# A two-layer cross-attention and RWKV kernel on eight cores: TensorE's order in the scan phase, the gate's mixes in two row quarters, the order of the last statistics

## The chip, the cores and the metric

The kernel runs on the 8 cores of one Trainium2 chip. Every core works on 4 of the 32 samples and talks to no other core. The metric is the device time in microseconds (us) of the slowest core.

## The reference, cut to what matters

```python
# layer 0: cross-attention over 64 tokens, 8 heads, with a residual
out0 = input + Wo @ softmax(q k^T) v
# layer 1: RWKV block, C = 256 channels, 32 heads of S = 8
xa = ln(x);  sx = shift(xa) - xa
t = tanh((xa + sx * maa_x) @ maa_w1).reshape(B, L, 5, 32)
mw, mk, mv, mr, mg = einsum('blfd,fdc->blfc', t, maa_w2)
xw, xk, xv, xr, xg = xa + sx * (maa_* + m*)            # "mixes"
w = exp(-exp(time_decay + tanh(xw @ decay_w1) @ decay_w2))
r, k, v = xr @ Wr.T, xk @ Wk.T, xv @ Wv.T;  g = silu(xg @ Wg.T)
# per token:  a = k v^T;  out = r (faaaa * a + s);  s = a + w * s
y = groupnorm(outs);  x = x + (y * g) @ Wo.T
xc = ln(x); sxc = shift(xc) - xc
rr = sigmoid((xc + sxc * fmaa_r) @ fWr.T)
kk = square(relu((xc + sxc * fmaa_k) @ fWk.T))
x = x + rr * (kk @ fWv.T)
```

## The kernel before, in words

Each engine has its own list of instructions, written out by hand, and runs it in order; semaphores join the lists. Layer 0 (`attention`) takes about the first 62 us and isn't touched. Then `rwkv` runs: the mixes and first products (62 to 78 us), the scan phase (78 to 97 us), group norm and output product (97 to 102 us), and the channel-mixing tail (102 to 112 us).

**The scan phase** has `NS` = 16 steps n: 8 key positions t for each of two channel tiles c (n 0 to 7 is tile 0, n 8 to 15 is tile 1). A step needs these things:
- TensorE spreads v over the rows of the heads: `spread_v(at)` makes the spread of step `SPREADS[at]`, with `SPREADS = [0, 1, 3, 2, 4, 6, 5, 7, 9, 8, 10, 12, 11, 13, 14, 15]`, into one of two PSUM banks in turn, so that it must wait until the spread before the last has been taken (`wait_spread_taken`).
- VectorE multiplies the spread by k (L1065) and runs the scan (L1074). For the steps 3, 6, 9 and 12 the product is GpSimd's: ScalarE copies the spread to SBUF (`copy_spread`, L1213) and GpSimd multiplies (L954).
- GpSimd multiplies r by the state (L975), for all steps but 15, whose product is VectorE's (L1054).
- TensorE sums these products by groups of four (`sum_rs`, L1393), group g at loop turn 4g + 6, the last group after the loop.

Between the steps each engine does other work, set by a table `BETWEEN`. TensorE's loop at turn n issues `spread_v(n + 2)`, then `BETWEEN[n]`, then a `sum_rs` if one is due. TensorE's entries of before: turn 1 the product k of tile 1 (L1280, as all `project` calls), 2 `mix_g` (L1303), 3 v of tile 1, 4 the decay of tile 1 (L1348), 5 r of tile 1, 7 and 9 `sum_ruk` (L1357), 10 `add_own(0)` (L1399), 12 and 13 the gate products. After the loop come `variance(0)` (L1411), `add_own(1)`, the last `sum_rs`, `variance(1)` and `variance(2)`. Both `sum_ruk` write bank 7, so the second waits for VectorE's `own_part(0)` (L1041), which reads the first.

VectorE has between its steps `ruk` (L1034: r, k and a vector, after steps 2 and 7), the mix differences of g (L1002, after steps 4 and 5), and `own_part` after 9 and 12. GpSimd has the two additions `add_token_g` (L960) ahead of its products of steps 7 and 8. ScalarE takes products out of PSUM in this order: v 0, decay 0, r 0, copy 3, k 1, v 1, copy 6, decay 1, r 1, copy 9, copy 12, then the two tanh of the gate (L1217), `square(0)` (L1236), the load of the table of ln and exp (L1248), `group_rstd(0)` (L1241, L1244), `square(1)`, `square(2)` and the last two `group_rstd`.

**The mix of the gate** has 32 rows of contraction: `low2` and `maa_w2g` lie on partitions 0 to 31, and two matmuls, one for each channel tile, use the same rows of TensorE's array. A float32 matmul of the program is two matmul instructions in the trace.

**The tail**: VectorE adds the residual of each half (L1113), takes its statistics (L172, L174) and normalises (L187), TensorE turns the result (L195) after some matmuls on zeros that keep its clock (L147), ScalarE (L1258) and VectorE (L1125) apply weight and bias, VectorE takes differences (L1136) and mixes (L981), TensorE does key (L1465), receptance (L1472) and value (L1479), ScalarE relu (L1271) and tanh (L1274), VectorE squares (L1153).

Of the kernel before, what the change touches and what calls it, by code (L numbers as in the profile page):

```python
# [20 lines left out]
P = 128  # L21
# [20 lines left out]
FIELDS0 = [("block", P), ("gamma", 1), ("beta", 1), ("wq", HP * CC), ("wk", HP * CC), ("bq", 2 * HP),  # L42
           ("wv", HP * CC), ("wo", HP * CC), ("bv", HP), ("bo", 1), ("ident", P)]
FIELDS = [*[(n, CT) for n in VECTORS],
          ("maa_w1", CT * MAA * MD), ("maa_w2", C), ("maa_w2g", C), ("decay_w1", CT * DD), ("decay_w2", C),
          *[(n, CT * C) for n in SQUARES],
          ("ones8", P), ("mean8", P), ("centre8", P), ("spread", HS * P), ("gather", 2 * 32)]

# [101 lines left out]
class Norm:  # L150


    def __init__(self, sb, sem, name):
# [13 lines left out]
        self.state_in = sem("state_in_" + name)  # L167
        self.diff_done = sem("diff_done_" + name)

    def moments(self, nc, dve, X, j):  # L170

        nc.vector.bn_stats(self.stat[:, j, :], X[:, j, :]).then_inc(self.stats_done, 1)  # L172
        dve.wait_ge(self.stats_done, j + 1)
        nc.vector.bn_aggr(self.mom[:, j, :], self.stat[:, j, :]).then_inc(self.moments_done, 1)  # L174

    def inverse_std(self, nc, act, eps, j):

# [65 lines left out]
def low_products(nc, pe, shared, pair, low_banks):  # L243

    maa_w1 = shared.par("maa_w1", CT)
    for bank, cols in zip(low_banks, (slice(0, P), slice(P, P + MD))):
        for ci in range(CT):
            pe.wait_ge(shared.low_input, CT * pair + ci + 1)
            ins = nc.tensor.matmul(bank, maa_w1[:, ci, cols], shared.xx[:, ci, pair * P:(pair + 1) * P],
                                   start=ci == 0, stop=ci == CT - 1)  # L250
        ins.then_inc(shared.low_product, 1)
# [559 lines left out]
def low_banks_of(shared, pair):  # L811

    first, second = ((2, 3), (7, 6))[pair]
    return shared.banks[first][:, 0:P], shared.banks[second][0:MD, T:T + P]


def rwkv(nc, sb, sem, shared, dram):
# [13 lines left out]
    vec = {n: par(n) for n in VECTORS}  # L831

    low1 = sb("low1", [P, T])
    low2 = sb("low2", [MD, T])
    xj = [sb(f"xj{j}", [P, CT, T]) for j in range(MAA)]
    dh = sb("dh", [P, T])
    we = sb("we", [P, CT, T])
# [106 lines left out]
    def gpsimd(pool):  # L944
        pool.wait_ge(S["mix_difference"], difference_count("r", None, 0))
        x = by_sample(xj[SRC["r"]][:, 0, :])
        nc.gpsimd.tensor_tensor(x, x, N1.xa[:, 0, :, 1:L + 1], ALU.add).then_inc(S["r_mixed"], 1)  # L947

        def products_with_k(n):
            c = STEPS[n][0]  # L950
            at = KV_BY_POOL.index(n)
            pool.wait_ge(S["spread_copied"], at + 1)
            pool.wait_ge(S["k_taken"], c + 1)
            nc.gpsimd.tensor_tensor(a[:, n, :, 1:L], by_sample(spread_copy[:, at % 2, :])[:, :, 0:L - 1],  # L954
                                    by_sample(k[:, c, :])[:, :, 0:L - 1], ALU.mult).then_inc(S["kv_by_pool"], 1)

        def add_token_g(c):
            pool.wait_ge(S["mix_difference"], difference_count("g", None, c))
            x = by_sample(xj[SRC["g"]][:, c, :])
            nc.gpsimd.tensor_tensor(x, x, N1.xa[:, c, :, 1:L + 1], ALU.add).then_inc(S["g_mixed"], 1)  # L960

        for n, (c, t) in enumerate(STEPS):
            if n + 2 in KV_BY_POOL:
                products_with_k(n + 2)
            if n in (7, 8):
                add_token_g(n - 7)
            if n in RS_BY_DVE:
                continue
            pool.wait_ge(S["state_ready"], n + 1)
            if n == 0 or t == 0:  # L970
                pool.wait_ge(S["r_taken"], c + 1)
            if n >= RING:

                pool.wait_ge(S["rs_summed"], GROUP * groups_before(n))
            nc.gpsimd.tensor_tensor(rs[:, n % RING, :], r[:, c, :], s[:, n % RING, :], ALU.mult)\  # L975
                .then_inc(S["rs_by_pool"], 1)

    def vector(dve):
# [111 lines left out]
        for c in range(CT):  # L1090
# [3 lines left out]
        nc.vector.tensor_tensor(x, x, N1.xa[:, 1, :, 1:L + 1], ALU.add).then_inc(S["r_mixed"], 1)  # L1094
        take_k()
        BETWEEN = {2: [lambda: ruk(0)], 4: [lambda: mix_difference("g", 0, None)], 5: [lambda: mix_difference("g", 1, None)],
                   7: [lambda: ruk(1)], 9: [lambda: own_part(0)], 12: [lambda: own_part(1)]}
        for n in range(NS):
            step(n)
            if n in RS_BY_DVE:  # L1100
# [16 lines left out]
        dve.wait_ge(S["residual_added"], 1)  # L1117
        N2.moments(nc, dve, X, 0)
        residual(1)
        N2.normalise(nc, dve, X, 0)  # L1120
        dve.wait_ge(S["residual_added"], 2)
        N2.moments(nc, dve, X, 1)

        dve.wait_ge(N2.turned, 2)
        nc.vector.tensor_scalar(N2.xa[:, 1, PAIR_SAMPLES[0], 1:L + 1], by_sample(turn2[0][1][:, 0:P]),  # L1125
# [48 lines left out]
    def scalar(act):  # L1174
# [86 lines left out]
                .then_inc(N2.affine_done, 1)  # L1261

        N2.inverse_std(nc, act, shared.eps, 0)
        affine(0, 0)
        N2.inverse_std(nc, act, shared.eps, 1)
        for c in range(CT):
            affine(1, c)
        act.preload_act_table(ACT.Tanh)
        for b in range(TT):
            act.wait_ge(S["key_product"], b + 1)  # L1270
            nc.scalar.activation(kk[:, b, :], key_bank[b], ACT.Relu).then_inc(S["key_relu"], 1)  # L1271
        for b in range(TT):
            act.wait_ge(S["receptance_product"], b + 1)
            nc.scalar.activation(rr[:, b, :], receptance_bank[b], ACT.Tanh, scale=0.5)\  # L1274
                .then_inc(S["receptance_tanh"], 1)

    def tensor(pe):
# [21 lines left out]
        def mix_g():  # L1299
            pe.wait_ge(S["low_tanh"], 2 * PAIRS)  # L1300
            pe.wait_ge(S["mix_difference"], difference_count("k", 1))
            for c in range(CT):
                nc.tensor.matmul(g_mix_bank[c], maa_w2g[0:MD, tile(c)], low2[:, :], start=True, stop=True)\  # L1303
                    .then_inc(S["g_mix_product"], 1)

        def project_low_decay(pair):
# [120 lines left out]
        for n in range(VRING):  # L1427
            spread_v(n)
        project("r", 0)
        BETWEEN = {1: [lambda: project("k", 1)], 2: [lambda: mix_g()], 3: [lambda: project("v", 1)],  # L1430
                   4: [lambda: project_decay(1)], 5: [lambda: project("r", 1)], 7: [lambda: sum_ruk(0)],
                   9: [lambda: sum_ruk(1)], 10: [lambda: add_own(0)], 12: [lambda: project_gate(0)],
                   13: [lambda: project_gate(1)]}
        for n in range(NS):
            if n + VRING < NS:
                spread_v(n + VRING)
# [1 line left out]
                between()  # L1438
            if n >= LAG and (n - LAG) % GROUP == GROUP - 1:
                sum_rs((n - LAG) // GROUP)  # L1440
        variance(0)
        add_own(1)
        sum_rs(NS // GROUP - 1)
        variance(1)
        variance(2)
# [105 lines left out]
def pack(inputs):  # L1551

    def l1(name):
        return np.asarray(inputs["L1_xattn_" + name])

    def padded(a):
        full = np.zeros((P, a.shape[1]), a.dtype)
        full[:a.shape[0]] = a
        return full

    f = {"maa_w1": tiles(l1("maa_w1")), "maa_w2": l1("maa_w2")[:4].reshape(P, C), "maa_w2g": padded(l1("maa_w2")[4]),
         "decay_w1": tiles(l1("decay_w1")), "decay_w2": padded(l1("decay_w2")), **constants()}
    order = row_order()
    for name in VECTORS:
        f[name] = l1(name).reshape(CT, P).T
    for name in ("gn_w", "gn_b"):
        f[name] = f[name][order]
    for name in SQUARES:
        f[name] = tiles(l1(name).T)
    f["Wo"] = f["Wo"][order]  # L1570
    f["Wg"] = f["Wg"].reshape(P, CT, CT, P)[:, :, :, order].reshape(P, -1)
    return np.ascontiguousarray(np.concatenate([f[name] for name, _ in FIELDS], 1))
# [26 lines left out]
```

## Time and profile before

| what | us |
|---|---|
| median of 3 runs (116.78 to 121.27) | 121.03 |
| the profiled execution's own time | 116.79 |
| its span, slowest core (all cores 114.2 to 114.8) | 114.8 |
| busy: PE, PEld, DVE, ACT, POOL | 103.8, 67.1, 87.4, 69.4, 45.7 |

The profile is of one execution, on its slowest core, core 7. PE is TensorE's matmul, PEld its weight load, DVE VectorE, ACT ScalarE, POOL GpSimd. The span runs from the first to the last instruction; the execution's own time is 1.99 us more. The granted TensorE clock is 0.997 of full speed or more on every core.

### The profile page before, as it was taken

What the parts mean: (1) busy time and instruction counts of PE and PEld (TensorE: products, weight loads), DVE (VectorE), ACT (ScalarE), POOL (GpSimd) and SP (SyncE); (2) the same over time, 40 slices, a digit from 0 to 9 for tenths busy, and PEclk for the clock granted to TensorE, in tenths of its full rate; (3) what the DMA queues carried; (4) which work ended last, traced back from release to release, by engine and by line L of the source; (5) the groups of instructions that cost most, each with busy time, mean ns of one, the idle gap of its engine ahead of it and who ended that gap; (6) DMA issues with size and microseconds to landing.
All of it is one profiled execution on the core that took longest, in us unless ns stands there. A gap on an engine that the chain in (4) does not pass through costs nothing.

```text
span 114.8 us, 2647 instructions; the slowest of 8 cores (114.2 to 114.8 us)
## 1 busy us (share of the span) xinstructions
PE 103.8 (90%) x934; PEld 67.1 (58%) x934; DVE 87.4 (76%) x216; ACT 69.4 (60%) x214; POOL 45.7 (40%) x93
## 2 busy tenths in 40 slices
PE   5999997999999999999887997989999699699990
PEld 2257755666646665666545654766785465344980
DVE  0337685878787789898686689999979999598852
ACT  3016698889988998899797956152152106823830
POOL 0001066283556656388558000023949995000000
PEclk9999999999999999999999999999999999999999
DMA  2991999800000000000000000000000000000002
GB/s 58 238 185 38 230 352 319 314 12 6 0 3 6 0 0 3 6 0 0 9 0 0 0 6 0 0 0 3 0 0 0 0 6 0 0 0 0 0 0 91
DMA packets 1980, 5.40 MB, mean 47 GB/s; under 512 B 432, under 2 KB 1584, under 8 KB 1840
## 3 DMA queue, kind: packets, MB, share of 16 engines
q1 hardware_dynamic: 1680, 4.91, 15.4%
q10 hardware_dynamic: 288, 0.33, 1.1%
q8 instruction: 7, 0.11, 0.4%
q14 instruction: 5, 0.04, 0.1%
HBM read 4.98 MB, written 0.26 MB: 46 GB/s over the span
## 4 chain that ended last, share of the span: by engine, by line
PE 65%; DVE 17%; ACT 8%; issue 4%; DMA 3%; DVEq 0%; ACTq 0%
PE psum L713 13%; PE psum L757 12%; PE psum L737 8%; PE psum L147 5%; PE psum L1380 4%; PE psum L693 3%; DMA X<-x_dram 3%; DVE xj L1002 3%; ACT probs L588 3%; PE psum L683 3%; PE psum L1280 3%; DVE s L1074 3%; PE psum L1465 2%; DVE xj L994 2%; DVE a L1065 2%
## 5 line engine op out<-in xcount | busy, mean ns | idle before, releaser
L400 POOL TENSOR_SCALAR probs<-probs,recip 128x256 f32<-128x256 f32 x63 | 29.2, 482 | 23.6 <-DVE recip L462 23.5
L588 ACT ACTIVATE probs<-psum,neg_max 128x256 f32<-128x256 f32 x64 | 29.9, 482 | 0.0
L456 DVE TENSOR_REDUCE neg_max<-psum 128x4 f32<-128x1024 f32 x16 | 19.5, 1218 | 2.4 <-PE psum L713 2.4
L713 PE MATMUL psum<-cd,qq 64*128 64x256 f32 x128 | 17.9, 395 | 0.7 <-ACT probs L588 0.6
L757 PE MATMUL psum<-pT,z 128*64 128x256 f32 x128 | 17.2, 391 | 1.3 <-DVE pT L486 1.3
L757 PEld LDWEIGHTS psum<-pT,z 128*64 128x64 f32 x128 | 8.2, 136 | 9.3 <-issue 4.8
L588 ACT ACTIVATION_READ_ACCUMULATOR probs<-psum,neg_max 128x1 f32 x64 | 13.6, 212 | 0.0
L737 PEld LDWEIGHTS psum<-ident,probs 64*128 64x128 f32 x256 | 9.5, 138 | 6.6 <-issue 6.1
L147 PE MATMUL psum<-idle 128*128 128x512 bf16 x40 | 12.0, 445 | 1.2 <-DVE idle L420 1.2
L713 PEld LDWEIGHTS psum<-cd,qq 64*128 64x128 f32 x128 | 12.0, 186 | 1.8 <-issue 0.7
L486 DVE COPY pT<-psum 128x512 f32<-128x512 f32 x16 | 10.9, 682 | 2.2 <-PE psum L737 2.1
L737 PE MATMUL psum<-ident,probs 64*128 64x64 f32 x256 | 11.5, 228 | 0.8 <-DVE xa_time L473 0.5
L975 POOL TENSOR_TENSOR rs<-r,s 128x256 f32<-128x256 f32 x15 | 10.8, 734 | 2.9 <-ACT r L1196 2.0
L613 ACT COPY pT<-psum 128x512 f32<-128x512 f32 x16 | 9.4, 589 | 4.1 <-PE psum L737 4.0
L1074 DVE TENSOR_TENSOR_SCAN s<-psum,a 128x256 f32<-128x256 f32 x16 | 10.8, 686 | 0.4
L1380 PE MATMUL psum<-v,params_sb 128*128 128x256 f32 x32 | 9.8, 399 | 0.4 <-DVE a L1065 0.3
L147 PEld LDWEIGHTS psum<-idle 128*128 128x128 bf16 x40 | 4.2, 116 | 5.8 <-issue 2.2
L1380 PEld LDWEIGHTS psum<-v,params_sb 128*128 128x128 f32 x32 | 5.5, 189 | 3.1 <-DVE a L1065 1.6
L469 DVE TENSOR_SCALAR qq<-psum,qq_bias 128x256 f32<-128x256 f32 x8 | 3.7, 480 | 3.9 <-PE psum L683 3.9
L1280 PE MATMUL psum<-xj,params_sb 128*128 128x256 f32 x24 | 6.3, 383 | 0.0
L947 POOL TENSOR_TENSOR xj<-xj,xa_time 128x256 f32<-128x256 f32 x1 | 0.7, 682 | 13.5 <-DVE xj L1002 13.5
L1065 DVE TENSOR_TENSOR a<-psum,k 128x252 f32<-128x252 f32 x12 | 4.9, 407 | 1.1 <-PE psum L1380 1.0
(144 smaller groups left out, 150.8 us busy)
## 6 DMA issues: line engine op xcount, KB each, us to landing
params_sb<-params_dram SPq DMA_DIRECT2D x1, 3408.0 KB, 14.3
cd<-ctx_dram SPq DMA_DIRECT2D x2, 256.0 KB, 6.6
params_sb<-params_dram SPq DMA_DIRECT2D x1, 322.5 KB, 7.0
params_sb<-params_dram ACTq DMA_DIRECT2D x1, 260.0 KB, 5.3
X<-x_dram SPq DMA_DIRECT2D x1, 256.0 KB, 3.9
out_dram<-X SPq DMA_DIRECT2D x2, 128.0 KB, 1.7
params_sb<-params_dram ACTq DMA_DIRECT2D x1, 65.0 KB, 3.6
state_sb<-state_dram SPq DMA_DIRECT2D x1, 32.0 KB, 3.3
```

The source lines that it names most:

```text
L147: nc.tensor.matmul(bank[:, :], self.idle[:, 0:P], self.idle[:, :], start=True, stop=True)
L400: nc.gpsimd.tensor_scalar(row, row, recip[:, s, n:n + 1], 1.0, ALU.mult, ALU.mult)\
L456: nc.vector.tensor_reduce(neg_max[:, g % 2, :], both_scores(g), mybir.AxisListType.X, ALU.max, negate=True)\
L486: nc.vector.tensor_copy(row_half(g, 1), blocks(turned[1])).then_inc(pT_by_dve, 1)
L588: nc.scalar.activation(probs[:, g % PROBS, h, q, :], scores(g, h)[:, q * C:(q + 1) * C], ACT.Exp, bias=neg_max[:, s, n:n + 1], accum_out=s ...
L713: ins = nc.tensor.matmul(scores(g, h)[:, q * C:(q + 1) * C], qq[HALF[h], m, v, q * P:(q + 1) * P], cd[HALF[h], m, :], start=True, stop=True)
L737: ins = nc.tensor.transpose(blocks(turned[r])[:, (h * QT + k) * QT + q, :], probs[rows, g % PROBS, h, q, k * P:(k + 1) * P], ident[rows, r ...
L757: ins = nc.tensor.matmul(acc[m % 2][HALF[h]], z[:, m, k, 2 * v + h, :], pT[:, g % 2, h, k, :], start=v == 0 and k == 0, stop=v == HP - 1 a ...
L975: nc.gpsimd.tensor_tensor(rs[:, n % RING, :], r[:, c, :], s[:, n % RING, :], ALU.mult)\
L1074: nc.vector.tensor_tensor_scan(s[:, n % RING, :], factors.rearrange("p b l -> p (b l)"), a[:, n, :, :].rearrange("p b l -> p (b l)"), 0.0, ...
L1280: ins = nc.tensor.matmul(bank, w[:, ci, cols], src[:, ci, :], start=ci == 0, stop=ci == CT - 1)
L1380: nc.tensor.matmul(spread_bank(n), spread[:, t, :], v1[:, c, :], start=True, stop=True)\
```

## The change: what it does

- `maa_w1` gets a second copy of the gate's 32 columns, so that the second low product has 64 output rows, and `low2` holds the gate's 32 rows twice, on partitions 0 to 31 and 32 to 63. `maa_w2g` holds the weights of tile 0 on the first 32 and those of tile 1 on the next 32. The two matmuls of `mix_g` so use two quarters of the array's rows. The load of the parameters has 64 columns fewer in all.
- TensorE's table: v of tile 1 from turn 3 to 4, the decay from 4 to 5 (ahead of r there), the first `sum_ruk` from 7 to 8, the gate products from 12 and 13 to 11 and 12. `add_own(1)` and `variance(0)`, in this order, go to turn 15, ahead of the last `sum_rs`.
- VectorE: `own_part(1)` after step 11 in place of 12. GpSimd: the additions ahead of the products of steps 6 and 7 in place of 7 and 8.
- The tail: the statistics of half 1 (L172) go ahead of the normalising of half 0, the aggregate behind it; ScalarE's inverse deviation of half 1 goes ahead of `affine(0, 0)`; the load of the tanh table goes from ahead of both relu to between them.

```diff
@@ FIELDS, Norm, low_products, low_banks_of
-          ("maa_w1", CT * MAA * MD), ("maa_w2", C), ("maa_w2g", C), ("decay_w1", CT * DD), ("decay_w2", C),
+          ("maa_w1", CT * (MAA + 1) * MD), ("maa_w2", C), ("maa_w2g", P), ("decay_w1", CT * DD), ("decay_w2", C),
...
+    def statistics(self, nc, X, j):
         nc.vector.bn_stats(self.stat[:, j, :], X[:, j, :]).then_inc(self.stats_done, 1)
+
+    def aggregate(self, nc, dve, j):
         dve.wait_ge(self.stats_done, j + 1)
         nc.vector.bn_aggr(self.mom[:, j, :], self.stat[:, j, :]).then_inc(self.moments_done, 1)
...
-    for bank, cols in zip(low_banks, (slice(0, P), slice(P, P + MD))):
+    for bank, cols in zip(low_banks, (slice(0, P), slice(P, P + 2 * MD))):
...
-    return shared.banks[first][:, 0:P], shared.banks[second][0:MD, T:T + P]
+    return shared.banks[first][:, 0:P], shared.banks[second][0:2 * MD, T:T + P]
...
-    low2 = sb("low2", [MD, T])
+    low2 = sb("low2", [2 * MD, T])
@@ gpsimd
-            if n in (7, 8):
-                add_token_g(n - 7)
+            if n in (6, 7):
+                add_token_g(n - 6)
@@ vector
-                   7: [lambda: ruk(1)], 9: [lambda: own_part(0)], 12: [lambda: own_part(1)]}
+                   7: [lambda: ruk(1)], 9: [lambda: own_part(0)], 11: [lambda: own_part(1)]}
...
         residual(1)
+        dve.wait_ge(S["residual_added"], 2)
+        N2.statistics(nc, X, 1)
         N2.normalise(nc, dve, X, 0)
-        dve.wait_ge(S["residual_added"], 2)
-        N2.moments(nc, dve, X, 1)
+        N2.aggregate(nc, dve, 1)
@@ scalar
         N2.inverse_std(nc, act, shared.eps, 0)
+        N2.inverse_std(nc, act, shared.eps, 1)
         affine(0, 0)
-        N2.inverse_std(nc, act, shared.eps, 1)
         for c in range(CT):
             affine(1, c)
-        act.preload_act_table(ACT.Tanh)
         for b in range(TT):
             act.wait_ge(S["key_product"], b + 1)
             nc.scalar.activation(kk[:, b, :], key_bank[b], ACT.Relu).then_inc(S["key_relu"], 1)
+            if b == 0:
+                act.preload_act_table(ACT.Tanh)
@@ tensor
             for c in range(CT):
-                nc.tensor.matmul(g_mix_bank[c], maa_w2g[0:MD, tile(c)], low2[:, :], start=True, stop=True)\
+                rows = slice(c * MD, (c + 1) * MD)
+                nc.tensor.matmul(g_mix_bank[c], maa_w2g[rows, :], low2[rows, :], start=True, stop=True)\
...
-        BETWEEN = {1: [lambda: project("k", 1)], 2: [lambda: mix_g()], 3: [lambda: project("v", 1)],
-                   4: [lambda: project_decay(1)], 5: [lambda: project("r", 1)], 7: [lambda: sum_ruk(0)],
-                   9: [lambda: sum_ruk(1)], 10: [lambda: add_own(0)], 12: [lambda: project_gate(0)],
-                   13: [lambda: project_gate(1)]}
+        BETWEEN = {1: [lambda: project("k", 1)], 2: [lambda: mix_g()], 4: [lambda: project("v", 1)],
+                   5: [lambda: project_decay(1), lambda: project("r", 1)], 8: [lambda: sum_ruk(0)],
+                   9: [lambda: sum_ruk(1)], 10: [lambda: add_own(0)], 11: [lambda: project_gate(0)],
+                   12: [lambda: project_gate(1)], 15: [lambda: add_own(1), lambda: variance(0)]}
...
-        variance(0)
-        add_own(1)
         sum_rs(NS // GROUP - 1)
```

## Rows read from the trace of the kernel before

**Rows 1.** The page, DMA issues: the parameters' load; size, us from issue to landing.

```profile
params_sb<-params_dram SPq DMA_DIRECT2D x1, 3408.0 KB, 14.3
```

**Rows 2.** The chain that ended last: start, length, what; from 83 us on.

```profile
83.19 0.86 PE psum L1280 x4
...
90.19 0.33 DVE own L1041
...
90.65 0.67 PE psum L1357 x2
91.32 0.43 PE psum L1380 x2
...
92.19 0.57 PE psum L1393 x8
...
95.11 0.88 PE psum L1280 x4
...
98.91 0.17 ACT sq L1236
...
104.54 1.51 PE psum L147 x7
```

**Rows 3.** Timeline, TensorE: start, length, engine, line, operation, operands, count, idle before.

```profile
72.32 0.73 PE L1295 MATMUL psum<-low,params_sb 32*128 32x128 f32 x16
...
81.43 1.12 PE L1303 MATMUL psum<-low,params_sb 32*128 32x256 f32 x4
...
84.79 0.70 PE L1380 MATMUL psum<-v,params_sb 128*128 128x256 f32 x2
```

**Rows 4.** Timeline, ScalarE and GpSimd, 84 to 89 us.

```profile
84.36 0.38 ACT L1213 COPY spread_copy<-psum 128x256 f32<-128x256 f32 x1
...
85.49 2.10 POOL L975 TENSOR_TENSOR rs<-r,s 128x256 f32<-128x256 f32 x3
...
87.54 0.73 POOL L954 TENSOR_TENSOR a<-spread_copy,k 128x252 f32<-128x252 f32 x1
...
88.22 0.87 POOL L960 TENSOR_TENSOR xj<-xj,xa_time 128x256 f32<-128x256 f32 x1
```

**Rows 5.** Timeline, VectorE, 81 to 96 us.

```profile
81.31 0.46 DVE L1034 SCALAR_TENSOR_TENSOR uk<-k,params_sb,r 128x256 f32<-128x256 f32 x1
...
84.52 0.42 DVE L1065 TENSOR_TENSOR a<-psum,k 128x252 f32<-128x252 f32 x1 [0.74 <-PE psum L1380]
...
85.96 0.68 DVE L1074 TENSOR_TENSOR_SCAN s<-psum,a 128x256 f32<-128x256 f32 x1
...
87.59 0.96 DVE L1034 SCALAR_TENSOR_TENSOR uk<-k,params_sb,r 128x256 f32<-128x256 f32 x1
...
88.48 0.41 DVE L1065 TENSOR_TENSOR a<-psum,k 128x252 f32<-128x252 f32 x1
88.92 1.27 DVE L1074 TENSOR_TENSOR_SCAN s<-psum,a 128x256 f32<-128x256 f32 x2
...
95.84 0.39 DVE L1065 TENSOR_TENSOR a<-psum,k 128x252 f32<-128x252 f32 x1
```

**Rows 6.** Timeline, end of the scan phase, 96 to 99 us.

```profile
96.69 1.28 ACT L1248 ACT_TABLE_LOAD   x1
...
96.99 0.42 DVE L1054 TENSOR_TENSOR rs<-r,s 128x256 f32<-128x256 f32 x1
...
97.78 0.64 PE L1393 MATMUL psum<-rs,params_sb 128*32 128x256 f32 x8
```

**Rows 7.** Timeline, the tail, 104 to 109 us.

```profile
104.47 0.46 ACT L1258 ACTIVATE xa_channel<-psum,params_sb 128x128 f32<-128x128 f32 x1 [0.87 <-PE psum L195]
...
105.08 0.42 DVE L1136 TENSOR_TENSOR sx_channel<-xa_channel 128x256 f32<-128x256 f32 x1
...
107.09 1.28 ACT L1268 ACT_TABLE_LOAD   x1
...
109.21 0.39 ACT L1271 ACTIVATE kk<-psum 128x256 f32<-128x256 f32 x1 [0.44 <-PE psum L1465]
```

More of the change, by code:

```diff
@@ L168, in __init__, with moments @@
         self.diff_done = sem("diff_done_" + name)
-    def moments(self, nc, dve, X, j):
+    def statistics(self, nc, X, j):
         nc.vector.bn_stats(self.stat[:, j, :], X[:, j, :]).then_inc(self.stats_done, 1)
+    def aggregate(self, nc, dve, j):
         dve.wait_ge(self.stats_done, j + 1)
         nc.vector.bn_aggr(self.mom[:, j, :], self.stat[:, j, :]).then_inc(self.moments_done, 1)
+    def moments(self, nc, dve, X, j):
+        self.statistics(nc, X, j)
+        self.aggregate(nc, dve, j)
     def inverse_std(self, nc, act, eps, j):
@@ L1559, in padded @@
         return full
-    f = {"maa_w1": tiles(l1("maa_w1")), "maa_w2": l1("maa_w2")[:4].reshape(P, C), "maa_w2g": padded(l1("maa_w2")[4]),
+    w1, w2g = l1("maa_w1"), l1("maa_w2")[4]
+    f = {"maa_w1": tiles(np.concatenate([w1, w1[:, 4 * MD:]], 1)), "maa_w2": l1("maa_w2")[:4].reshape(P, C),
+         "maa_w2g": padded(np.concatenate([w2g[:, 0:P], w2g[:, P:C]], 0)),
          "decay_w1": tiles(l1("decay_w1")), "decay_w2": padded(l1("decay_w2")), **constants()}
```

## The prediction, made blind

> **What bounds the kernel now.** I read the spans of the cores first (114.2 to 114.8 us, clock full everywhere, so clock is no term), then the chain that ended last, then each engine's timeline along it.
>
> In the scan phase the chain changes hands [rows 2]. Up to 84.5 us it is TensorE's: product v of tile 1 at 83.19, then a spread, for which VectorE stood still 0.74 us before its product of step 5 at 84.52 [rows 5]. To 90.5 us it is VectorE's steps. VectorE's own part (90.19) then releases TensorE's second `sum_ruk` at 90.65, which waited for bank 7, and from there to 95.99 TensorE runs without a gap to the end of the second gate product. ScalarE takes over: tanh, square, and the table load at 96.69 for 1.28 us [rows 6], then Ln and Exp of `group_rstd(0)`, and only at 98.82 can it take `square(1)` (in the chain, 98.91 for its second half). The last `sum_rs` had ended earlier, 97.78 + 0.64 = 98.42 [rows 6]. So at this join two chains arrive: ScalarE's at 98.82, VectorE's and TensorE's at 98.42. From 99 us every step hangs on the one before; in the tail TensorE's matmuls on zeros and the turn behind them set the pace.
>
> **The change, part by part.** Unit prices from the chain [rows 2]: a product of four matmuls 0.86 us, a spread or another pair 0.43, `sum_rs` 0.57. After a wait, a spread takes 0.70 from the release to its end [rows 3].
>
> *The mix in two quarters.* Before, the four matmuls take 1.12 us, next work starting 1.06 after them. The sixteen matmuls of `mix`, whose neighbours use different row quarters, take 0.73 [rows 3]; one after the other, at the g mix's pace of 0.265 for 256 columns, they would take 16 x 0.13 = 2.1. So neighbours on different rows do overlap. Bounds for the new mix: 1.06 (no overlap) to 0.43 (one pair fully under the other); I take 0.5, nearest to the sixteen. TensorE then is through at 82.0 in place of 82.56. Its next two spreads are those of steps 6 and 5. Step 6's ends at 82.4; step 5's waits for the product of step 4 on VectorE, which ends at 82.68, so it ends at 82.68 + 0.06 + 0.70 = 83.44. With a mix of 1.06 it would end at 83.42 by flow. The quarters are worth nothing at this place.
>
> *v of tile 1 behind that spread.* VectorE's stall of 0.74 goes: scan 4 and the g difference end at 83.78, so step 5 starts at 83.7 instead of 84.52, and scan 5, g difference and all are through at about 85.2. What is late next is step 6, whose product is GpSimd's. Its copy on ScalarE stands behind ScalarE's taking of v. v is now made 83.44 to 84.30, taken to 84.70, and copy 6 starts at 84.6 instead of 84.36 [rows 4] and ends at 84.98; GpSimd's product 85.04 to 85.77; scan 6 at 85.82. Before it was 85.96 [rows 5]. So of the 0.8 us won, 0.14 is left.
>
> *TensorE from there.* The spread of step 7 waits for copy 6: 85.03 to 85.73. The decay (86.16) and r (87.02) come behind it now; before, r ended at 86.35. That is the largest shift of the change, +0.67. Then step 9's spread 87.45, `sum_rs` 88.02, step 8's spread 88.45 to 88.65 (before: released at 87.28, ended 87.98). Step 8 on VectorE began at 88.48 before, but not because of that spread: `ruk(1)` ahead of it took 0.96 us where `ruk(0)` took 0.46 [rows 5]; it stood beside GpSimd's product 87.54 to 88.27 [rows 4]. This 0.5 us is the cover. Now `ruk(1)` waits for r's taking (87.47), starts about 87.5 beside the GpSimd addition that ends at 87.8, and ends at 88.1 to 88.2. Step 8 starts when its spread is there, 88.5 to 88.7: late by 0 to 0.2. I take 0.05.
>
> The Trainium skill's page "SBUF — State Buffer", section "SBUF: two separate sides", says that VectorE and GpSimd share one pair of ports under a lock held for a whole instruction, and that a VectorE instruction with two SBUF inputs needs it. The trace's 0.96 against 0.46 agrees. By that rule `ruk(1)` could wait a whole GpSimd instruction wherever it falls; with the 0.73 of such a row it would end at 88.7, and step 8 would still start there.
>
> *GpSimd a step earlier.* Its starts follow at 0.68 us (three in 2.10 and 0.05 overlap) [rows 4]. With the first addition ahead of product 6 the row is: 4 at 85.7, 5 at 86.4, g at 87.1, 6 at 87.8, step 9's a at 88.65 (0.2 us of it for `ruk(1)` pushing in, as 0.87 against 0.67 for the additions), ready 89.38. VectorE's scan 9 ran at 89.53 before, as the second of two in 1.27 us from 88.92 [rows 5]. A cover of 0.15 us, so nothing is lost; if it fails, each 0.1 us more costs 0.1. The second addition ends at 90.0, long before the gate products.
>
> *From the own part to the last step.* `own_part(0)` keeps its place after scan 9, so `sum_ruk(1)` still starts at 90.65 (+0.05). From its end at 91.32 TensorE has: spread 0.43, add_own 0.43, `sum_rs` 0.57, spread, gate 0, spread, gate 1, spread: 4 x 0.43 + 0.43 + 0.57 + 2 x 0.86 = 4.44, ends 95.76. Gate 1 is now ahead of the last spread and ends at 95.34, before at 95.99: 0.65 us earlier. The last spread ends at 95.76, and VectorE wants it at 95.84 [rows 5]: a cover of 0.08.
>
> *ScalarE.* tanh at 95.37, square to 96.03, table 1.28 to 97.33, Ln and Exp to 98.27: `square(1)` could start at 98.18, against 98.82. `variance(0)` is made behind `add_own(1)` by 97.2, in time.
>
> *Last sums.* Step 15's product with r ends at 97.41 (96.99 + 0.42) and nothing stands ahead of the last `sum_rs`: 97.46 + 0.64 = 98.10, against 98.42. Both arms now meet at 98.18. Gain at the join 0.64, less 0.05 for step 8: 0.59 us. The variance, Ln, Exp, gating and output product behind it move with it unchanged.
>
> *The tail.* VectorE does the statistics (0.43) in the pause it had, so normalising half 0 begins at 0.07 later; ScalarE's Ln and Exp of half 1 now stand ahead of `affine(0, 0)`, which starts 0.23 later than at 104.47 and ends at 105.12 in old time. The difference, before at 105.08, starts at 105.17 [rows 7], and normalising half 1 behind it is 0.09 late. The seven matmuls on zeros end only at 106.05 [rows 2], 0.2 after that result was ready, so 0 to 0.1 of it passes. From both sides: nothing to 0.5 late, the latter if the aggregate comes only where it came before. I take 0.06. The tanh table's 1.28 us between the relu: relu 0 by 107.8, table to 109.07, relu 1 at 109.21 as before [rows 7]; cover 0.14, gain none, as the value products come only after both receptances.
>
> The Trainium skill's page "ScalarE: Activation LUTs", section "What ACT_TABLE_LOAD costs", gives about 1283 ns for the load and about 1380 ns more for a drain. This trace shows 1.28 us with the next instruction 0.01 behind it; by the page's sum the load would end at 110.4.
>
> The wider low product and the parameters' load (14.3 us, landed before layer 0 is half through) [rows 1], 64 of 6816 columns shorter, cost nothing.
>
> Sum, against the profiled execution: 116.79 - 0.59 + 0.06 = 116.26, say 116.3 us. The median of the three runs shown, 121.03, lies 4.2 us above that execution with the same kernel; by the same sum it would be 120.5.
>
> **Rivals.**
> 1. *The stall of step 5 goes and isn't given back.* If step 6 isn't held by copy 6, VectorE's whole row from there comes 0.7 earlier, and own part, gates and last sums with it: 116.3 - 0.7 = 115.6. For: the stall is the longest of VectorE in the phase. Against: ScalarE runs in order, and copy 6 stands behind v.
> 2. *r's lateness comes through; slower.* If step 8 was held before by its spread and not by `ruk(1)`, the 0.67 reaches VectorE at step 8: own part, `sum_ruk(1)`, gates and last sums all 0.67 late, the join at 98.85, and with the tail's 0.06 it is 116.79 + 0.03 + 0.06 = 116.9. It decides if step 8 starts after about 89.05 in old time. Against: that spread ended 0.5 us ahead of the step.
> 3. *The table is dearer between two relu.* A load as long again (a second 1.28) in the place where the cover is 0.14 puts relu 1 1.1 later; its square and the tanh behind it reach the value part 0.45 late: 116.7. Against: both loads of this trace have their successors right behind.
> 4. *It doesn't do what it says*: the quarters don't overlap, 1.06 us as before. By the working above that changes nothing; 116.3 as well.
>
> **How the numbers follow.** Forecast (with 4): 0.60; rival 1: 0.13; rival 2: 0.15; rival 3: 0.06; something else 0.06. The forecast's own range is 115.9 to 116.8 (late step 8 by 0.2, tail by 0.3 on one side; quarters and shorter waits, 0.3, on the other). For 8 in 10 it goes down to 115.5 for rival 1. Upwards rival 2 needs 116.9, but a median over runs that scatter like those shown, 116.78 to 121.27, can stand at 120.5, so the upper end is 120.8. A change under 2% (2.3 us), about what a measurement of this kernel can tell from none, is what all cases give: within 2% 0.89; faster by more 0.07 for gains that add up beyond rival 1, slower by more 0.04.
>
> **What would show it.** Right: no VectorE stall ahead of step 5, but one ahead of scan 6 for GpSimd; r of tile 1 ending some 0.7 later; both tanh of the gate 0.6 earlier; `square(1)` right behind Exp or right behind the last `sum_rs`, within 0.1 us of each other; the tail from the output product to the end within 0.1 us of its 11.2. Wrong: step 8 over 0.3 us late, a stall at scan 9 or at the last spread, or relu 1 waiting for its table.

## The result, and the profile after

The changed kernel takes 117.61 us (median of 13 executions, 116.68 to 118.34), the kernel before 116.78 (median of 13, 116.35 to 121.27). Ratios, core spans and counts, here and below, leave out slow executions, in which a die is late at a lower clock or the time is over 1.5% above the fastest (six of the kernel before, 119.81 us or more; its other seven lie at 116.35 to 116.78). The ratio is 1.008, 95% interval 1.005 to 1.0112. So the changed kernel is 0.8% slower, within the 2% of "no change", and its median lies 1.3 us above the forecast of 116.3.

The profiled execution took 117.82 us, 1.03 more than the one of before, on core 7 again. Its scan phase begins 0.19 us earlier than before (first step at 77.81 against 78.00), so I add 0.19 to its times to compare them with before, and call that "old time".

**How the cores stand.** Spans of the changed kernel:

```profile
core 5: 114.6 us, clock 0.999
core 6: 114.3 us, clock 1.000
core 7: 116.0 us, clock 0.997
```

Seven cores stand at 114.3 to 115.0, as before; one stands apart. That is so in most executions: in 8 of 13 some core is at 115.4 to 116.5 (9 of 104 core spans), not always the same one (1, 3, 4, 5, 6 and 7 occur), and the median core (the median of all core spans) takes 114.5, where in the kernel before it takes 114.3 (run again, below). In four of the other five executions the time is 2.1 to 2.8 us above the longest core span, in place of 1.8 to 2.0.

**The chain that ended last**, start, length, what (to be read beside [rows 2]):

```profile
81.31 0.63 PE psum L1312 x4
...
85.97 0.86 PE psum L1288 x4
86.83 0.43 PE psum L1389 x2
87.27 0.57 PE psum L1402 x8
87.84 0.64 PE psum L1389 x2
...
90.76 0.67 PE psum L1366 x2
91.43 0.43 PE psum L1389 x2
91.86 0.43 PE psum L1408 x2
92.29 0.57 PE psum L1402 x8
92.86 0.63 PE psum L1389 x2
...
95.65 0.43 PE psum L1389 x2
96.08 0.57 PE psum L1402 x8
96.65 0.63 PE psum L1408 x2
97.28 0.45 PE psum L1420 x2
97.72 0.02 issue
97.75 0.48 ACT group_rstd L1248
...
98.67 0.24 ACT sq L1243
...
101.02 1.35 PE psum L1459 x4
```

The mix is shorter (0.63 for 1.06). But r of tile 1 (85.97) and all behind it is late, and the spread of step 8 (87.84) now releases VectorE. `sum_ruk(1)` starts at 90.76, in old time 0.30 later than at 90.65. Each pair of matmuls that stands right behind a `sum_rs` takes 0.63 and not 0.43. The kernel before had this already, in the two spreads behind the `sum_rs` at 92.19 [rows 2], which take 1.06 and not 0.86:

```profile
92.76 1.06 PE psum L1380 x4
```

At 97.75 `group_rstd(0)` waits for its variance, which only ends at 97.72.

**VectorE's timeline**, start, length, idle time before in brackets, beside [rows 5]:

```profile
83.51 0.41 DVE L1071 TENSOR_TENSOR a<-psum,k 128x252 f32<-128x252 f32 x1
...
85.62 0.69 DVE L1080 TENSOR_TENSOR_SCAN s<-psum,a 128x256 f32<-128x256 f32 x1 [0.61 <-POOL a L960]
...
87.28 0.61 DVE L1040 SCALAR_TENSOR_TENSOR uk<-k,params_sb,r 128x256 f32<-128x256 f32 x1
88.57 0.42 DVE L1071 TENSOR_TENSOR a<-psum,k 128x252 f32<-128x252 f32 x1 [0.69 <-PE psum L1389]
...
95.34 0.69 DVE L1080 TENSOR_TENSOR_SCAN s<-psum,a 128x256 f32<-128x256 f32 x1
96.12 0.42 DVE L1071 TENSOR_TENSOR a<-psum,k 128x252 f32<-128x252 f32 x1
```

The stall ahead of step 5 is gone; 0.61 us of it stands ahead of scan 6, and 0.69 ahead of step 8, where there was none. Step 15 (96.12) now starts 0.09 after the end of the scan ahead of it; before (95.84) it started 0.08 before that end:

```profile
95.23 0.69 DVE L1074 TENSOR_TENSOR_SCAN s<-psum,a 128x256 f32<-128x256 f32 x1
```

TensorE's last `sum_rs` waits for VectorE's product of step 15 with r:

```profile
97.87 0.64 PE L1402 MATMUL psum<-rs,params_sb 128*32 128x256 f32 x8 [0.16 <-DVE rs L1060]
```

**ScalarE's timeline**, the join and the tail, beside [rows 6, 7]:

```profile
95.69 0.39 ACT L1224 ACTIVATE g<-psum 128x256 f32<-128x256 f32 x1 [0.91 <-PE psum L1288]
...
96.36 1.28 ACT L1255 ACT_TABLE_LOAD   x1
97.75 0.47 ACT L1248 ACTIVATE group_rstd<-psum,eps 128x256 f32<-128x256 f32 x1
...
104.50 0.44 ACT L1265 ACTIVATE xa_channel<-psum,params_sb 128x128 f32<-128x128 f32 x1
...
107.28 0.38 ACT L1277 ACTIVATE kk<-psum 128x256 f32<-128x256 f32 x1 [0.32 <-PE psum L1472]
107.68 1.28 ACT L1279 ACT_TABLE_LOAD   x1
109.10 0.38 ACT L1277 ACTIVATE kk<-psum 128x256 f32<-128x256 f32 x1
```

**The end.** VectorE's last instructions, first in the changed kernel, then in the kernel before:

```profile
112.02 0.48 DVE L1172 SCALAR_TENSOR_TENSOR X<-rr,X 128x128 f32<-128x128 f32 x2
```

```profile
112.13 0.49 DVE L1165 SCALAR_TENSOR_TENSOR X<-rr,X 128x128 f32<-128x128 f32 x2
```

They end at 112.50 and at 112.62. As the profile counts, that is 0.12 us earlier, in old time 0.07 later. Yet the core ends 1.3 us later. The waits of SyncE's queue, first the changed kernel, then the kernel before:

```profile
SPq L75 <- DMA out_dram<-X: 2.8, 1, 2.8
```

```profile
SPq L75 <- DMA out_dram<-X: 1.4, 1, 1.4
```

The last store of the output is waited for 1.4 us longer: 1.4 less 0.12 is 1.3, the difference of the spans. The DMA view shows what else moved there. Changed kernel, core 7, the bytes per slice (40 slices of 2.9 us) and two of its rows:

```profile
GB/s 46 221 201 33 162 186 332 354 180 6 0 3 6 0 0 3 6 0 0 8 0 0 6 0 0 0 0 3 0 0 0 6 0 0 0 0 0 0 48 48
...
q8 instruction: 8, 0.13, 0.4%
...
out_dram<-X SPq DMA_DIRECT2D x2, 128.0 KB, 2.7
```

Before, core 7:

```profile
GB/s 58 238 185 38 230 352 319 314 12 6 0 3 6 0 0 3 6 0 0 9 0 0 0 6 0 0 0 3 0 0 0 0 6 0 0 0 0 0 0 91
...
q8 instruction: 7, 0.11, 0.4%
...
out_dram<-X SPq DMA_DIRECT2D x2, 128.0 KB, 1.7
```

Queue 8 fetches instructions, 16 KB at a time (0.13 MB in 8); single fetches are the lone 6s and 9s in the GB/s row. On this core the changed kernel has one more. The DMA records put its start at 112.72 us and its length at 1.39 us, on top of the stores, issued at 111.74 and 112.53; the last landed at 115.64.

The fetch as such isn't new: of the eight cores of the kernel before, one fetches at 109.7 us, three at 115.2 to 115.4, after the end, and four not at all after 100 us; of the changed kernel's, one at 112.7, two at 115.7 and 116.1, and five not at all.

So on this core nearly all of the loss has a place, and it isn't the computation. What the runs had to tell was why the predicted 0.53 us of gain was missing, and whether the fetch really costs the time and whose it is.

### The profile page after: what moved, and what is told of

Read it like the earlier page. It is cut to its first block, busy times and chain, and to the rows that moved or that the text cites. A ratio compares the mean times of both kernels' runs of the same rounds, so it can differ in the third digit from the quotient of the medians.

```text
span 116.0 us, 2647 instructions; the slowest of 8 cores (114.3 to 116.0 us)
## 1 busy us (share of the span) xinstructions
PE 103.5 (89%) x934; PEld 66.8 (58%) x934; DVE 87.0 (75%) x216; ACT 69.2 (60%) x214; POOL 45.7 (39%) x93
## 4 chain that ended last, share of the span: by engine, by line
PE 73%; DVE 13%; ACT 6%; issue 3%; DVEq 0%; ACTq 0%
PE psum L719 13%; PE psum L763 12%; PE psum L147 9%; PE psum L743 8%; PE psum L1389 5%; PE psum L1288 4%; PE psum L699 3%; PE psum L689 3%; ACT probs L594 3%; DVE xj L1008 3%; PE psum L1472 2%; DVE xj L1000 2%; PE psum L1479 1%; PE psum L1402 1%; DVE s L1080 1%
```

## The experiments

Each kernel was timed in five rounds beside the kernel before. A "late core" is a core span of 115.1 us or more (all others are at 113.1 to 115.0).

**The kernel before again**, unchanged.

> The kernel before once more, unchanged, so that its executions stand beside those of the others with each core's span. Theory (late code fetch): in the changed kernel 7 of 13 executions have one core or two whose span is 115.4 to 116.5 us while the others are at 114.0 to 114.9; in the profiled one that core's last store landed 1.4 us late, beside a 16 KB code fetch at 112.72. If that comes from the change, no undisturbed execution here has a core over 115.2, and the times lie at 116.3 to 116.8. Rival (chance of the chip): here too about half of the executions have such a core, and the ratio is 1.00 all the same.

Ratio 0.9998 (0.9971 to 1.0025), 2 late cores of 80. Those two were in the profiled execution, 117.47 us, where fetches started at 112.75 us (core 1) and 112.27 (core 3). The kernel before can be struck as well, here only seldom.

**Quarters alone** (the low product, `low2`, `maa_w2g` and `mix_g` as changed, nothing else):

```diff
-                nc.tensor.matmul(g_mix_bank[c], maa_w2g[0:MD, tile(c)], low2[:, :], start=True, stop=True)\
+                rows = slice(c * MD, (c + 1) * MD)
+                nc.tensor.matmul(g_mix_bank[c], maa_w2g[rows, :], low2[rows, :], start=True, stop=True)\
```

> Only the gate's mix in two row quarters and the doubled low columns. Theory: the mix takes 0.63 in place of 1.06 us, both following spreads, v of tile 1 and the copy for step 6 come 0.4 earlier, VectorE's stall ahead of step 5 shrinks from 0.74 to about 0.3, and step 8 starts about 0.3 earlier: 116.3 by the compute chain, ratio 0.997. Rival (my own working for the changed kernel, where quarters were worth nothing): ratio 1.000. A core with a late store would add 1.3 us to a single execution.

Ratio 0.9977 (0.992 to 1.0034): not told from no change by the ratio. But the median core takes 113.9 us against 114.3. Five of its six executions are at 115.92 to 116.43, and the sixth has a late core. VectorE's timeline (core 6):

```profile
83.79 0.42 DVE L1065 TENSOR_TENSOR a<-psum,k 128x252 f32<-128x252 f32 x1 [0.32 <-PE psum L1381]
...
86.86 0.97 DVE L1034 SCALAR_TENSOR_TENSOR uk<-k,params_sb,r 128x256 f32<-128x256 f32 x1
87.75 0.41 DVE L1065 TENSOR_TENSOR a<-psum,k 128x252 f32<-128x252 f32 x1
```

In the old order the shorter mix goes straight off the stall of step 5 (0.32 left of 0.74), and scan 6 and step 8 keep no wait.

**The order alone** (TensorE's table, GpSimd's additions, own part and last sums as changed, no quarters):

```diff
-        BETWEEN = {1: [lambda: project("k", 1)], 2: [lambda: mix_g()], 3: [lambda: project("v", 1)],
+        BETWEEN = {1: [lambda: project("k", 1)], 2: [lambda: mix_g()], 4: [lambda: project("v", 1)],
...
```

> Only the orders of the scan phase (TensorE's table, the additions on GpSimd, own part 1, last sums); mix and tail as before. Theory: v of tile 1 stands behind the spread of step 5, r 0.7 later, step 8 waits 0.7 on TensorE, and the earlier gates are eaten up: the compute chain ends within 0.2 us of before or later by up to 0.4, ratio 1.000 to 1.004. Rival (first prediction): both arms meet 0.6 earlier, ratio 0.995.

Inconclusive: only one execution counts, 116.55 us with a median core of 114.5, and so there is no ratio. As far as one execution tells, the quarters are worth nothing in this order: the kernel with both (the change without the tail, below) has 114.4.

**The tail alone** (statistics order, table between the two relu; scan phase and mix as before):

```diff
+        dve.wait_ge(S["residual_added"], 2)
+        N2.statistics(nc, X, 1)
         N2.normalise(nc, dve, X, 0)
-        dve.wait_ge(S["residual_added"], 2)
-        N2.moments(nc, dve, X, 1)
+        N2.aggregate(nc, dve, 1)
...
+            if b == 0:
+                act.preload_act_table(ACT.Tanh)
```

> Only the tail's order: statistics of half 1 ahead of normalising half 0, inverse deviations together, tanh table between the two relu. Theory: the compute chain is 0.05 us longer (ratio 1.000 to 1.001). Rival: the late fetch of code at the end comes from this part, since here the instructions around the end move; then cores at 115.4 to 116.5 appear here and the ratio is about 1.007.

Ratio 1.0112 (1.0087 to 1.0136), 12 late cores of 32, all four executions with at least one: more than the whole change costs, where I had expected next to nothing. The waits of SyncE's queue on two cores of the same execution, core 3 and core 0:

```profile
SPq L75 <- DMA out_dram<-X: 2.8, 1, 2.8
```

```profile
SPq L75 <- DMA out_dram<-X: 1.6, 1, 1.6
```

All cores, from the DMA records (us from the span's start; fetches after 100 us, landing of the last store):

```
core 0: fetch [], store landed 113.85
core 1: fetch [116.14], store landed 114.10
core 2: fetch [], store landed 113.72
core 3: fetch [112.47], store landed 115.37
core 4: fetch [], store landed 113.98
core 5: fetch [], store landed 114.20
core 6: fetch [112.71], store landed 115.46
core 7: fetch [112.34], store landed 115.26
```

Exactly the three cores whose fetch starts at 112.3 to 112.8 are late, by 1.4 us against the others (about 114.0).

**The tail's two edits apart**: the statistics order only, and the table only.

```diff
+            if b == 0:
+                act.preload_act_table(ACT.Tanh)
```

> Of the tail only the order of statistics, normalising and inverse deviations; the tanh table where it was, ahead of both relu. The whole tail alone gave 1.0112, with two or three of eight cores at 115.5 to 116.2 us and a 16 KB code fetch at 112.3 to 112.7 on each of these in the profile. Theory (the table's new place moves that fetch): ratio 1.000 to 1.001 here, cores over 115.2 as rare as in the kernel before. Rival (the statistics' order moves it): ratio 1.01 and such cores in nearly every execution.

> Only the tanh table between the two relu. Theory: the late fetch comes with it, ratio about 1.01, two or three cores at 115.5 to 116.2 in nearly every execution, compute chain unchanged. Rival: nothing happens, ratio 1.000, and the cause is in the statistics' order.

Ratios 1.0025 (0.9991 to 1.006) and 1.0026 (0.9988 to 1.0064), with 0 and 1 late cores of 80. The statistics order alone brings no late cores, as its theory said, and the table alone next to none, against its theory. In this comparison the kernel before had 18 late cores of 256 and a median of 116.88, so how often a core is struck differs between comparisons, and these ratios say little. Neither edit alone has the 1.1% of both. Both show 2.0 to 3.0 us between span and time (before 1.8 to 2.1), and in both profiles the last fetches start at 116.0 to 116.3, after the last store.

**The change without the tail** (scan phase and quarters as changed, old tail):

> The changed kernel with the tail of before: quarters and the orders of the scan phase. Theory: the scan phase is worth nothing (the last square starts where it did, step 8 being 0.3 late), so 116.5 and a ratio of 0.999 to 1.002; all of the loss of 0.8% lies in the tail. Rival (part of the loss is the scan phase's): ratio 1.004 or more.

Ratio 1.0003 (0.9952 to 1.0055) from six executions, 3 late cores of 48, median core 114.4 against 114.3. The whole scan part, quarters and order together, is worth nothing, which is what the changed kernel's own profile shows. In its profile, core 4's fetch started at 112.59 and its store landed at 115.64. Core 7 of the same execution is late too, at 116.2 us, but without any fetch after 100 us: its VectorE ended only at 114.08, and its store landed 1.74 us later, as usual. So not every late core is a late store.

**v of tile 1 back at turn 3**, so that r comes earlier; else as the kernel without the tail:

```diff
-        BETWEEN = {1: [lambda: project("k", 1)], 2: [lambda: mix_g()], 4: [lambda: project("v", 1)],
-                   5: [lambda: project_decay(1), lambda: project("r", 1)], 8: [lambda: sum_ruk(0)],
+        BETWEEN = {1: [lambda: project("k", 1)], 2: [lambda: mix_g()], 3: [lambda: project("v", 1)],
+                   4: [lambda: project_decay(1)], 5: [lambda: project("r", 1)], 7: [lambda: sum_ruk(0)],
                    9: [lambda: sum_ruk(1)], 10: [lambda: add_own(0)], 11: [lambda: project_gate(0)],
...
```

> As no_tail, but v of tile 1 at turn 3, the decay at 4 and the first sum at 7, as before; the gates stay at 11 and 12. Theory (v behind the spread of step 5 is what gives the stall back): with the quarters v is ready 0.4 us earlier than before, copy 6 follows, VectorE's stalls ahead of step 5 and of scan 6 are both under 0.2, step 8 starts 0.5 to 0.7 earlier, and the earlier gates come on top: 115.7, ratio 0.993. Rival (GpSimd's row or the own part's wait for bank 7 takes it back): ratio 0.998 or more.

Ratio 0.9979 (0.9941 to 1.0018), the fastest execution 115.76; the median core takes 113.7 us, 0.6 less than before, but half of the executions have a late core. The output product starts at 100.45 against 101.19. So the lateness of v and r is what ate the gain, and the fetch hides even this. Most of the gain is the quarters', which alone had 113.9; the earlier gates and sums add about 0.2. The expected 0.993 wasn't seen, and the stall ahead of step 5 was 0.32, not under 0.2.

**Whose instructions?** The next four kernels ask this. In three of them 25 matmuls on zeros ahead of the scan phase are cut into 50 of half the width: the same busy time, 25 matmuls and 25 weight loads more in TensorE's list. In the fourth ScalarE gets 49 waits more that are fulfilled anyway.

```diff
-        shared.keep_clock(nc, banks[5], 9)
+        shared.keep_clock_in_halves(nc, banks[5], 9)
...
+    def keep_clock_in_halves(self, nc, bank, n):
+        for _ in range(2 * n):
+            nc.tensor.matmul(bank[:, 0:256], self.idle[:, 0:P], self.idle[:, 0:256], start=True, stop=True)
```

The tail alone, with halves:

> The tail's two edits as in the run tail, and the 25 matmuls on zeros ahead of the scan phase as 50 with half the columns: 50 more instructions on TensorE (a load and a matmul each 25), the same busy time. Theory (the late 16 KB fetch, on queue 8, is of TensorE's instructions, and comes when its stream has been read to a certain place): it comes some 50 of its instructions earlier, before the last stores, ratio 1.000, no core over 115.2. Rival (it is another engine's, or hangs on the clock time alone): 1.011 as in tail, with late cores in nearly every execution.

The tail alone, with ScalarE's waits:

> The tail's two edits, and 49 more waits on ScalarE, all on a semaphore set long before, in its idle time at the start. Theory (the fetch is TensorE's): nothing changes against tail, 1.011. Rival (it is ScalarE's, whose order both tail edits touch): the fetch moves, ratio 1.000 to 1.003.

The kernel with v at turn 3, with halves, and the kernel before, with halves:

> v_early_old_tail with the matmuls on zeros in halves. Theory (TensorE's fetch): no late stores, every undisturbed execution at 115.7 to 116.1, ratio 0.993 to 0.995; this would beat both kernels. Rival: 0.998 as in v_early_old_tail, half of the executions with a core 1.2 us late.

> The kernel before with the matmuls on zeros in halves. Theory: the kernel before lost to late stores only in some executions (15 of 32 in the last comparison, 2 of 15 in the first); now in none: 116.3 to 116.5, ratio 0.997 to 1.000. Rival: as the kernel before, with its scatter.

| kernel | without | late cores | with | late cores |
|---|---|---|---|---|
| tail, halves | 1.0112 | 12 of 32 | 1.000 (0.9983 to 1.0018) | 0 of 80 |
| tail, ScalarE's waits | 1.0112 | 12 of 32 | 1.0128 (1.0093 to 1.0163) | 21 of 72 |
| v at turn 3, halves | 0.9979 | 7 of 96 | 0.9925 (0.9896 to 0.9954) | 0 of 40 |
| before, halves | 0.9998 | 2 of 80 | 0.9991 (0.9973 to 1.0008) | 0 of 96 |

The column "without" is from the comparisons above. The four kernels with additions were timed together, beside a kernel before with 1 late core of 232, so the two tails, 0 of 80 and 21 of 72, can be compared directly. More instructions for TensorE cure it, more for ScalarE don't. With the halves the last fetch starts at 105.3 to 107.2 us on every core, as a lone 6 some slices ahead of the store's 92. The tail with halves:

```profile
GB/s 42 232 204 37 164 162 295 314 304 0 0 3 6 0 0 9 0 0 0 9 0 0 0 6 0 0 0 3 0 0 6 0 0 0 0 0 0 6 0 92
...
q8 instruction: 8, 0.13, 0.5%
...
out_dram<-X SPq DMA_DIRECT2D x2, 128.0 KB, 1.7
```

The number of fetches is that of the changed kernel (8); their place made the difference. The kernel with v at turn 3 and the halves is 0.75% faster than the kernel before (115.58 to 115.80 us in five executions), and no late core blurs it.

**The whole change, with halves**, all 25, or only the 9 behind `mix(0)` (L1425 of the changed kernel, L1416 of the one before; 9 matmuls and 9 loads more):

> The changed kernel whole, with 25 of its matmuls on zeros (those ahead of the scan phase) cut into 50 of half the width: the same busy time, 50 matmul instructions more in TensorE's list. Theory (the loss of 0.8% is a fetch of TensorE's instructions beside the last store; the scan phase itself gives and takes nothing): ratio 0.999 to 1.003, no undisturbed execution with a core at 115.1 us or more, the last fetch of every core before 108 us. Rival (the changed order itself costs the 0.8%, and the late fetch only goes with it): 1.006 to 1.010, the late cores still there.

> The changed kernel with only the 9 matmuls on zeros at L1416 cut into 18 halves: 18 matmul instructions more instead of 50. If the fetch falls at a fixed place of TensorE's list, 18 instructions more bring the late fetch (112.3 to 112.8 us) forward by a third of what 50 do (which brought it to 106.4 to 107.2 us): to about 110.5 us, ahead of the stores, and the ratio is 0.999 to 1.004. Rival (the fetch falls where chance puts it, and 50 more only happened to suit): late cores as often as in the changed kernel, 1.006 to 1.010.

All 25: 1.0007 (0.9982 to 1.0032), 1 late core of 64, where none was expected; why it was late was not recorded. In the profile the six cores with spans of 114.2 to 114.5 fetch at 106.4 to 107.1, as foretold, and the two longer ones (116.2 and 118.4) at 108.4 and 110.4. The 9 alone: 0.9977 (0.995 to 1.0004), 116.24 to 116.69 us, no late core of 80. The changed kernel's 1.008 is gone in both, though the changed kernel itself wasn't timed again beside them (the kernel before had 4 late cores of 160 there). The median core stays at 114.5, 0.2 above the 114.3 of the kernel before: a small part of the loss is in the computation after all. The fetches of the second, from the DMA records, start at 108.56 to 109.01 on all eight cores, and no store lands after 114.05; I had put them at 110.5. They come forward, but not in proportion to the instructions added. It comes nearer to proportion if one counts from the early fetches of kernels without halves, which occur at 109.0 to 110.2 on some cores in six of their profiles: from the mean of the three in the change without the tail (109.7), 18 instructions more bring the fetch 0.8 us forward and 50 more 3.1, as an estimate. This doesn't tell what puts the fetch off to 112 us or later on other cores. SyncE's wait is back at its old length:

```profile
SPq L75 <- DMA out_dram<-X: 1.4, 1, 1.4
```

## Why the prediction was wrong, point by point

Two steps failed. In the scan phase the times of TensorE's spreads were sized too low, and step 8 was taken as 0.05 us late where it is 0.28; the gain of 0.59 at the join so came to 0. And the end of the program, from the last computation to the last store, was left out as a constant, where 1.4 us came in. The points in order of time:

- **The mix in quarters**, 0.5 from the end of one to the next: it took 0.63. Worth "nothing at this place": right for the changed order, where the two waits behind it are other ones; alone it makes the median core 0.4 us faster. The likely reason, read from the chains and not tested: there v stands ahead of the spread of step 5, which so starts when TensorE gets to it and not when VectorE's product of step 4 is done.
- **The stall of step 5** goes and comes back at scan 6: right. Scan 6 starts at 85.81 in old time, forecast 85.82. Rival 1 falls with it.
- **r of tile 1** is late: its product ends at 86.83, in old time 87.02, as forecast.
- **Step 8, the step that failed in the scan phase.** Taken as 0.05 late; it is 0.28 late (88.76 in old time), and `sum_ruk(1)` 0.30. The prediction had what decides, the spread, and put its end at 88.45 to 88.65, for a price of 0.43 to 0.63 behind the `sum_rs`; then it took the low end, with no reason given. The spread took 0.64 and ended at 88.67 in old time. `ruk(1)` was no bound: it ended at 87.89 (88.08 in old time, forecast 88.1 to 88.2), 0.69 us before step 8. The cover of 0.5 us was `ruk(1)`'s length of 0.96 before, while a GpSimd instruction ran; now it took 0.61 and covered nothing. That is rival 2's mechanism at under half its size (0.28 for 0.67): it was to decide if step 8 came after 89.05, and step 8 came 0.3 before that.
- **TensorE from 91.32 to the last spread**, 4.44 us: 4.65. The price of 0.43 for a pair behind a `sum_rs` was wrong by 0.2; it occurs there once, and once more ahead of `variance(0)`. The kernel before had taken 4.67 for the same pieces (91.32 to 95.99), which the sum from unit prices missed. The gate products end 0.15 earlier, not 0.65, and the tanh behind them with them.
- **`variance(0)` "by 97.2, in time": failed.** It ends at 97.91 in old time, 0.71 after the forecast: 0.51 for the last spread (96.27 in old time, forecast 95.76; of this 0.30 from `sum_ruk(1)` and 0.21 from the price), and 0.20 for `add_own(1)`'s 0.63 in place of 0.43. The table is there at 97.64, but Ln waits until 97.75, in old time 0.04 before the 97.98 of before. `square(1)` starts at 98.82 in old time, as before. The last `sum_rs` (97.87 + 0.64, in old time 98.70) is 0.28 later than before, not 0.32 earlier. VectorE's row was 0.28 to 0.30 late from step 8 on, and step 15 (96.31 in old time, before 95.84) is 0.47 late, as its spread came 0.51 after the forecast: the cover of 0.08 ahead of the last spread failed as well. Gain at the join 0, forecast 0.59.
- **GpSimd's row, and scan 9's cover of 0.15**: no stall at scan 9; right.
- **The tail**, 0.06 late: the output product starts 0.02 later in old time than before, VectorE's last instruction ends 0.07 later, so the tail took 0.05; right. Table between the relu: 107.68 + 1.28, then relu 1 at 109.10, 0.04 after its product; right, rival 3 doesn't occur. The Trainium skill's page "ScalarE: Activation LUTs", section "What ACT_TABLE_LOAD costs", gives about 1283 ns for a load and 1380 ns for a drain. An estimate from these would put relu 1 at 107.68 + 1.283 + 1.380 = 110.34; the trace disagrees, by 1.2 us.
- **The end of the program**: not in the prediction at all. I took the 1.4 us of the last store and the 1.99 between span and time as constants. The store's wait was 2.8 us. This step costs most of the measured loss: with more TensorE instructions, which move the fetch away from the stores, the changed kernel is at 1.0007 and 0.9977.

To the last computation I forecast 0.53 us of gain, and 0.07 of loss came: 0.6 of the 1.3 us between forecast and median. The other 0.7 is the end. Rival 4 (the quarters don't overlap) didn't occur: 0.63 for 1.06. The time was forecast inside a range of 115.5 to 120.8, and 117.61 lies in it, but that is luck: its upper part was made for the scatter of the runs, not for anything that happened here.

Shown: on 10 of the 11 late cores of the profiles the last store lands late, beside a fetch of instructions; the eleventh is core 7 of the change without the tail. More instructions in TensorE's list move that fetch and take the late cores away: 1 of 360 in the five kernels with halves. Open: why the tail's edits move it, though they leave TensorE's list as long as it was; and why in one execution some cores fetch at 112 us and others not at all. No run tried to take the fetch away altogether, or to lengthen VectorE's or GpSimd's list.

## What to carry to other kernels

When a median moves by about 1 us and no engine's last instruction did, look at the spans of all cores and at the wait for the last store before explaining it by the edit; an instruction fetch in the last slices can cost more than the edit is worth, and here 18 instructions more on TensorE moved it. Time an order change with that fetch kept away from the stores, or compare the median core. And price a short pair of matmuls by the row with the same neighbour ahead of it, not by the commonest row: behind `sum_rs` it was 0.63 and not 0.43. A cover worked out from an instruction that was itself held up is no cover.

## What the runs showed of the hardware

- A 16 KB fetch of instructions that starts 111.9 to 112.8 us into the program, beside the last stores, lasts 1.0 to 1.6 us (others 0.9 to 1.5), and the store lands late. In the profiles of all these runs, the last store landed 2.6 to 3.4 us after VectorE's last instruction on the 10 cores with such a fetch, and at most 2.0 after it on the 118 others, those that fetched at 105 to 111 or after 114 us among them.
- Between the longest core span and the time lie 2.0 to 3.0 us in all 20 executions of the two kernels with one of the tail's edits each, whose profiles have a fetch after the last store (116 us), and at most 1.93 in all 45 executions of the kernels with halved matmuls. That the fetch is the cause was not tried by itself, and the profiles of the changed kernel and of the tail alone have such fetches too (116.1) with 1.8 us, where another core was the late one.
- Four matmuls of 256 columns on two row quarters take 0.63 us, on one quarter 1.06.
- `ruk(1)` ends 0.28 us after the GpSimd instruction that ran when it began: before (88.55 against 88.27), and after (87.89 against 87.61). Their lengths are 0.96 and 0.61. The Trainium skill says in "SBUF — State Buffer", section "SBUF: two separate sides", that the two engines' shared ports are locked for a whole instruction; the trace agrees with it in these two cases, in which the end of GpSimd's instruction set the length. The first GpSimd instruction is in [rows 4]; the second:

```profile
86.92 0.69 POOL L966 TENSOR_TENSOR xj<-xj,xa_time 128x256 f32<-128x256 f32 x1
```
